# Two-layer feature-interaction network on eight cores: chunk 2's squares, its layer 0 and the splitting of w1 in another order at the head

### What does this kernel compute?

```python
x0 = h = inputs                                  # (1024, 32, 64)
for i in range(2):                               # W0 (128, 32*32), W1 (128, 64*32)
    z = einsum('bhd,bmd->bhmd', h, x0).reshape(batch, H * M, dim)
    out = relu(einsum('bcd,oc->bod', z, Ws[i]) + bs[i][None, :, None])
    if i == 0: h, final0 = out[:, :64], out[:, 64:]
    else:      final1 = out
result = sum(concatenate([final0, final1], axis=1), axis=-1)   # (1024, 192)
```

### Which lines change?

ScalarE rounds all four pieces of w1 before it takes up chunk 1's relu, and does part of chunk 2's work (squares, the high part of one layer-0 tile) before the rounding of group (1,0,2), with the sums of chunk 1 in two halves around it. GpSimd splits all of w1 before it takes any item. VectorE combines chunk 2's squares one item earlier. TensorE issues all of layer 0 of chunk 2 but its low parts and squares ahead of the low parts of group (1,0,1), and one of chunk 2's layer-0 tiles is split where it was plain. The diff:

```diff
--- before.py
+++ after.py
@@ -39,7 +39,7 @@
 
 
 
-L0_POOL_LOWS = [0, 0, 0, 1, 0, 1, 0, 1, 0, 1, 0, 1, 0, 1, 1, 0]
+L0_POOL_LOWS = [0, 0, 1, 1, 0, 1, 0, 1, 0, 1, 0, 1, 0, 1, 1, 0]
 
@@ -332,35 +332,43 @@
             high_w1(1)
             sums0(0, 0)
             sums0(0, 1)
-
-            for c in range(CHUNKS):
+            high_w1(2)
+            high_w1(3)
+
+            relu_h(1)
+            fetch_a(2)
+            high((1, 0, 1))
+            sums0(1, 0)
+            squares(2)
+            high((0, 2, 0))
+            square_highs(2)
+            high((1, 0, 2))
+            fetch_p(1, 0)
+            sums0(1, 1)
+            high((1, 0, 3))
+
+            for c in range(1, CHUNKS):
                 high((1, c, 0))
-                if c == 0:
-                    high_w1(2)
-                if c > 0:
-                    fetch_p(c, 1)
+                fetch_p(c, 1)
                 if c + 1 < CHUNKS:
                     relu_h(c + 1)
                 if c + 2 < CHUNKS:
                     fetch_a(c + 2)
                 high((1, c, 1))
-                if c == 0:
-                    high_w1(3)
                 if c + 1 < CHUNKS:
                     sums0(c + 1, 0)
                 if c + 1 < CHUNKS:
                     sums0(c + 1, 1)
-                if c > 0:
-                    relu1(c - 1)
+                relu1(c - 1)
                 if c + 2 < CHUNKS:
                     high((0, c + 2, 0))
                 high((1, c, 2))
                 if c + 1 < CHUNKS:
                     fetch_p(c + 1, 0)
-                if c + 2 > 1 and c + 2 < CHUNKS:
+                if c + 2 < CHUNKS:
                     squares(c + 2)
                 high((1, c, 3))
-                if c + 2 > 1 and c + 2 < CHUNKS:
+                if c + 2 < CHUNKS:
                     square_highs(c + 2)
             relu1(CHUNKS - 1)
 
@@ -380,9 +388,9 @@
                 pool.wait_ge(w1h_ready, i + 1)
                 nc.gpsimd.tensor_tensor(w1l[:, some], w1f[:, some], w1h[:, some].bitcast(F32), ALU.subtract).then_inc(w1l_ready, 1)
 
+            for i in range(GROUPS):
+                low_w1(i)
             for item in ORDER:
-                if item[0:2] == (1, 0):
-                    low_w1(item[2])
                 if pool_lows[item]:
                     some = slice(0, pool_lows[item])
                     pool.wait_ge(zh_ready, pool_count[item])
@@ -489,7 +497,9 @@
                     products1(c, i)
                 if in_place[before]:
                     low_place(before)
-                if ORDER[n - 3][0] == 0 and ORDER[n - 3][1] > 1:
+                if before == (0, 2, 0):
+                    low_squares(2)
+                elif ORDER[n - 3][0] == 0 and ORDER[n - 3][1] > 2:
                     low_squares(ORDER[n - 3][1])
                 if in_place[item]:
                     place_products(item)
@@ -634,6 +644,11 @@
             for item in ORDER[2:]:
                 wait_bank(item)
                 floats(item, highs(item))
+                if item == (1, 0, 1):
+
+                    continue
+                if item == (0, 2, 0):
+                    lows((1, 0, 1))
                 lows(item)
```

### What does the profiler show before the change?

The page is one execution under the profiler, slowest core; times in us unless marked ns, Lnnn a source line. Parts: engine busy times, 40 slices in busy tenths (PEclk is TensorE's granted clock), DMA queues, the critical chain, the costliest instruction groups (busy, mean ns, idle before and its releaser), DMA issues.

```text
span 262.6 us, 3076 instructions; the slowest of 8 cores (261.1 to 262.6 us)
## 1 busy us (share of the span) xinstructions
PE 250.0 (95%) x905; PEld 170.5 (65%) x905; DVE 230.3 (88%) x204; ACT 235.0 (89%) x486; POOL 234.5 (89%) x84
## 2 busy tenths in 40 slices
PE   1997889999999999999999999999999999999994
PEld 1443356675867767685867768586776758587772
DVE  1567988899999999999999999999999999988951
ACT  3685999999999999999999999999999999998921
POOL 1561999999999999998999899998999999899980
PEclk9999999999999999999999999999999999999999
DMA  6999329294662929476482828557381846043000
GB/s 140 310 266 275 84 62 219 92 208 142 135 226 65 223 88 200 149 153 203 107 224 70 228 98 183 176 126 235 77 234 61 190 162 147 13 99 71 0 0 10
DMA packets 12593, 37.76 MB, mean 144 GB/s; under 512 B 1440, under 2 KB 2016, under 8 KB 10784
## 3 DMA queue, kind: packets, MB, share of 16 engines
q1 hardware_dynamic: 12272, 37.20, 53.1%
q10 hardware_dynamic: 224, 0.23, 0.4%
q0 software_dynamic: 80, 0.13, 0.2%
HBM read 21.73 MB, written 0.10 MB: 83 GB/s over the span
## 4 chain that ended last, share of the span: by engine, by line
ACT 39%; issue 20%; PE 17%; POOL 12%; DVE 5%; DMA 4%; SPq 1%; ACTq 1%; DVEq 0%; POOLq 0%
ACT zh L286 11%; POOL zl L391 10%; ACT out L304 8%; ACT p_ps L316 7%; ACT zh L289 4%; PE out L596 4%; DMA w1f<-w 4%; PE out L583 3%; PE out L615 3%; PE out L582 3%; DVE sq L438 3%; ACT r L322 3%; ACT h L298 2%; DVE p_ps L460 2%; POOL w1l L381 2%
## 5 line engine op out<-in xcount | busy, mean ns | idle before, releaser
L391 POOL TENSOR_TENSOR zl<-z,zh 128x1536 fp32r<-128x1536 f32 (+2 forms) x70 | 223.7, 3247 | 10.7 <-ACT zh L286 10.2
L455 DVE TENSOR_TENSOR z<-p_ps,q_sb 128x1536 f32<-128x1536 f32 (+1 forms) x63 | 121.4, 1928 | 3.8 <-PE out L596 3.0
L286 ACT ACTIVATE zh<-z 128x1536 fp32r<-128x1536 f32 (+2 forms) x70 | 95.1, 1368 | 4.1 <-DVE z L455 3.9
L582 PE MATMUL out<-zh,w1h 128*128 128x512 f32 x185 | 73.2, 396 | 1.5 <-ACT zh L286 1.5
L583 PE MATMUL out<-zh,w1l 128*128 128x512 f32 x185 | 73.1, 395 | 0.0
L615 PE MATMUL out<-zl,w1h 128*128 128x512 f32 x185 | 61.4, 439 | 1.0 <-POOL zl L391 1.0
L615 PEld LDWEIGHTS out<-zl,w1h 128*128 128x128 f32 x185 | 34.7, 188 | 17.8 <-issue 8.9
L596 PE MATMUL out<-z,w0f 128*128 128x512 f32 x98 | 44.3, 592 | 0.0
L582 PEld LDWEIGHTS out<-zh,w1h 128*128 128x128 f32 x185 | 34.8, 188 | 11.3 <-issue 3.3
L583 PEld LDWEIGHTS out<-zh,w1l 128*128 128x128 f32 x185 | 34.8, 188 | 8.3
L304 ACT ACTIVATE out<-out,small_sb 64x64 f32<-64x64 f32 x128 | 35.1, 274 | 0.4
(11 more groups left out here) (59 smaller groups left out, 195.4 us busy)
## 6 DMA issues: line engine op xcount, KB each, us to landing
q_sb<-spread SPq DMA_DIRECT2D x14, 1280.0 KB, 9.6
p_sb<-h SPq DMA_DIRECT2D x60, 256.0 KB, 4.0
w1f<-w SPq DMA_DIRECT2D x4, 256.0 KB, 9.4
q_sb<-spread SPq DMA_DIRECT2D x1, 768.0 KB, 7.6
q_sb<-spread SPq DMA_DIRECT2D x1, 512.0 KB, 9.0
p_sb<-w SPq DMA_DIRECT2D x2, 128.0 KB, 5.6
p_sb<-w SPq DMA_DIRECT2D x1, 256.0 KB, 5.9
p_sb<-picks ACTq DMA_DIRECT2D x1, 160.0 KB, 3.0
```

Of the source, the lines that this page charges most:

```text
L286: nc.scalar.activation(zh[:, slot(item), some], z[:, slot(item), some], ACT.Copy).then_inc(zh_ready, 1)
L391: nc.gpsimd.tensor_tensor(zl[:, slot(item), some], z[:, slot(item), some], zh[:, slot(item), some].bitcast(F32), ALU.subtract).then_inc(zl ...
L455: nc.vector.tensor_tensor(z[:, slot(item), 0:n], p.unsqueeze(1).to_broadcast([P, n, N]), q[:, 0:n], ALU.mult).then_inc(z_ready, 1)
L582: nc.tensor.matmul(bank(item), wh[j], zh[:, slot(item), j], start=opens(item, j), stop=False)
```

### How fast was the old version?

| | |
|---|---|
| time, median of 3 runs | 264.34 us (264.22 to 264.51) |
| the profiled execution | 264.44 us, span of its slowest core 262.6 us |
| granted TensorE clock of the eight cores | 0.998 to 1.0 |
| busy: TensorE, ScalarE, GpSimd, VectorE | 250.0, 235.0, 234.5, 230.3 us |
| TensorE busy in 18 to 22, 22 to 26, 26 to 30, 30 to 35 us | 4.00, 2.53, 3.01, 3.96 us |
| GpSimd busy in 35 to 40, 40 to 50, 50 to 65 us | 5.00, 10.00, 15.00 us |

### What did the forecast say?

TensorE was taken to bound the kernel, without a gap from about 34 us to its last stage. GpSimd's 0.9 us earlier start plus 0.3 us of slack gave 264.3 - 1.2 = 263.1 us, between 262.0 and 264.1.

### What happened to the run time?

The edit hardly moved the run time (-0.39%).

The changed kernel takes 263.32 us against 264.47 us of the kernel before on the same chips (medians of 22 runs each). The ratio is 0.9961, 95% interval 0.9949 to 0.9974, which is 1.0 us off, from 0.7 to 1.3; the ratio leaves out one run of the kernel before and three of the changed one (281 to 298 us), in which some cores were granted a lower TensorE clock (0.87 to 0.97 in the changed kernel). The forecast was 263.1 us, in a range of 262.0 to 264.1.

A forecast was written before the change was run, and what follows sets the result against it.

The forecast's parts named there:

- TensorE alone would gain 2.2 us: TensorE, chunk 0 and layer 0 of chunk 2: both gaps go and the split tile saves matmul work, 2.2 us in all.
- two gaps of 1.0 us: TensorE's waits of 0.99 us for GpSimd's low parts of group 1 and 1.04 us for chunk 2's sum of squares.
- 0.17 us for the split tile: Layer-0 tile of chunk 2: three passes of 0.23 us for two of 0.43 save TensorE 0.17 us.
- GpSimd sets what is kept: GpSimd runs eleven ops without a pause from group 3, so TensorE keeps a lead of only 1.2 us.
- GpSimd's start on group 3 moves by 0.9 us: ScalarE hands group 3 over at about 33.5 us, so GpSimd starts it 0.9 us earlier than at 34.41.
- the split tile as 1.3 us of GpSimd's stretch and 0.6 us of ScalarE's: Before group 3: one tile of about 1.3 us enters GpSimd's busy stretch, and ScalarE gets 0.6 us of new work.
- the lead is cut at GpSimd's eighth op: Group 1 of chunk 2: the op ends at 60.0 us, TensorE takes it at 60.27; TensorE's lead there is 1.2 us.
- The 0.3 us: Slack at group 1 of chunk 2, between GpSimd's end at 60.0 us and TensorE's use at 60.27 us.
- 1.2 us came out: Whole kernel: the lead TensorE keeps, 0.9 + 0.3 = 1.2 us, comes off 264.3 us.
- the early roundings of w1 cost nothing: ScalarE's early roundings cost nothing, since it idles 1.36 us before 20.28 us.
- The way to the other side: ScalarE, 0.4 us later out of the head, feeds GpSimd later; extra tile never regained: 264.7 us; slower had chance 0.06.

### Why was the prediction right?

- **The main cause.** The change closes two gaps of TensorE in chunk 0, one for GpSimd's low parts of group 1 and one for the sum of squares of chunk 2. GpSimd, which comes only 0.84 us earlier, takes 1.0 us of that back in chunk 1, where TensorE now waits for it twice. Counted from the first matmul of layer 1, TensorE is 2.34 us ahead at the squares of chunk 2 (9.87 for 12.21 us), 1.36 at those of chunk 3 (26.25 for 27.61), and 1.16 at its last matmul (235.56 for 236.72). The time fell from 264.47 to 263.32 us.
- **That TensorE alone would gain 2.2 us** held in sum: 2.34. It was added up from two gaps of 1.0 us and 0.17 us for the split tile. On five of eight cores the gaps were 0.7 and 1.3 us; the sum is the same. The 0.17 us are not there: with the tile plain again the squares of chunk 2 came at 9.81 us, with it at 9.87. So the two gaps gave all of it.
- **That GpSimd sets what is kept** was the step that made the difference, and it held both ways. With GpSimd's splits of w1 put back between its items, it started group 3 of chunk 0 1.96 us later and the kernel took 265.6 us, slower than before. With one tile less for it in chunk 1, TensorE's lead at chunk 3 grew by 0.42 us, and the kernel took 263.02 us.
- **That GpSimd's start on group 3 moves by 0.9 us, when ScalarE hands that group over,** held: 0.84, and GpSimd idles 0.32 us for ScalarE just before. One term of it was wrong, the split tile as 1.3 us of GpSimd's stretch and 0.6 us of ScalarE's. With the tile plain again GpSimd started at 11.69 us all the same, and the kernel took 263.68 us, ratio 0.9962 for 0.9961. The tile fills idle time: VectorE's product of group 2 sets when ScalarE rounds group 2, and all that ScalarE hands over after it.
- **That the lead is cut at GpSimd's eighth op, group 1 of chunk 2, to 0.9 + 0.3 = 1.2 us,** named the wrong place and the wrong slack. Counted like that from group 3 of chunk 0, the lead is cut at the second and third op, in groups (1,1,0) and (1,1,1), by 0.50 us each; at the eighth nothing is lost. The 0.3 us were read from the listed start of the low parts, and TensorE was busy with the plain tile for 0.4 us more. So the slack in the kernel before was about 0.7 us, at the third op (it ends at 34.40 + 3 x 3.47 = 44.8 us, TensorE is free at 44.66 + 0.86 = 45.5) as at the eighth.
- **That 1.2 us came out** is therefore in part luck. GpSimd's 0.84 us and a slack of 0.7 allow 1.5 us. Behind (1,1,1) 1.38 us of it are there, as TensorE is slower right behind a wait (three low parts took 0.80 us there, 0.70 elsewhere). At the squares of chunk 3, a limit that the forecast did not name, another 0.1 us goes: TensorE's next matmul comes 0.34 us behind them, 0.25 before the change. At the last matmul 1.16 us are left, and the last 0.1 us is within what cores of one kernel differ by.
- **That the early roundings of w1 cost nothing** held, and they gain nothing by themselves: with them and GpSimd's early splits alone the kernel before stayed at a ratio of 1.0001, both gaps open. Neither half of the change works alone. GpSimd's earlier work only makes room; the early squares and the order use it. But of that order the part on TensorE was not needed: with the low parts of group 1 back ahead of layer 0, the kernel took 263.31 us. That order and the split tile were each taken back singly; the kernel without both was not run.
- **The way to the other side**, ScalarE 0.4 us later out of the head, is there in size (its rounding of group (1,1,1) starts 15.17 us after the first matmul of layer 1, 14.83 before), and cost at most the 0.1 us at the squares of chunk 3. It shows as the next limit once GpSimd is relieved: the squares of chunk 3 then held TensorE up by 0.42 us.

The Trainium skill, "GPSIMD Engine Reference", section 3.1, gives about 2.6 cycles an element for a two-input op and 4497 ns for 2048 elements. An estimate from that page for 1536 elements is 3.4 us; the trace has 3.48, 3% more.

The share of busy time did not tell the gain: TensorE's is 95% on the page before and 96% on the page after, while its work hardly changed. The Trainium skill, "Trainium Kernel Development and Optimization", section "Performance Expectations", calls matmul busy time a bad metric for how close a kernel is to roofline (the limit that the hardware sets), as matmuls are pipelined. The traces agree as far as they go: on the two cores compared above it is 250.8 us before and 250.9 after, though the last matmul comes 1.16 us earlier.

### What carries over to other kernels?

When a gap of the bounding engine is closed, look for the next engine that feeds it without a pause, and compare when each of its ops ends with when it is used: at most the shift of the feeder plus its smallest slack is gained, and not the gap. Take the slack to the moment when the bounding engine is free, from its starts and the length of its work, and not to a listed start. Count the times from an instruction behind the loading head, on a core that agrees with its neighbours, since the head varied from core to core by more than the change was worth. An op moved onto a busy engine costs nothing where that engine would have waited for a later input anyway.

### What did the hardware show that was not expected?

Two of GpSimd's w1 splits, of one shape, in the changed kernel, core 4, beside VectorE:

```profile
16.18 0.68 DVE L425 TENSOR_TENSOR h_split<-h,h_split 64x512 fp32r<-64x512 f32 x1 [4.52 <-ACT h L298]
16.74 2.40 POOL L389 TENSOR_TENSOR w1l<-w1f,w1h 128x512 fp32r<-128x512 f32 x1 [1.41 <-ACT w1h L255]
16.79 1.21 DVE L419 TENSOR_TENSOR z<-q_sb 128x1024 f32<-128x1024 f32 x1
...
19.97 1.28 POOL L389 TENSOR_TENSOR w1l<-w1f,w1h 128x512 fp32r<-128x512 f32 x1 [0.83 <-ACT w1h L255]
```

The first took 2.40 us and the other 1.28; the difference is about the 1.21 us of the VectorE product that reads both inputs from `q_sb`. All 16 cores of the two profiled executions show it, with 2.39 to 2.43 us. Beside products that read one input from `p_ps` no such stretching is seen. The Trainium skill, "SBUF — State Buffer", section "SBUF: two separate sides", says that a VectorE op with two SBUF inputs and a GpSimd op exclude each other for a whole instruction, whichever starts first. The sum of durations agrees. By the records GpSimd's op had started 0.05 us ahead of that product and yet was the one stretched. But VectorE's op before it, which reads both inputs from SBUF too, ran from 16.18 to 16.86 us, so VectorE was first; whether that is why GpSimd had to wait is not shown.

On single cores of some executions about 0.8 us is lost between the squares of chunks 3 and 4: with TensorE's order put back, 15.78 us on core 0 and 15.00 on core 1. The trace of core 0 shows why:

```profile
51.66 0.60 ACT L269 ACTIVATE a_ps<-q_sb 128x512 f32<-128x512 f32 x1 [0.97 <-DMA q_sb<-spread]
```

ScalarE waits 0.97 us for the fields of chunk 4, whose transfer was issued at 39.72 us and took about 11.9 us to land; VectorE's products and the sum of squares follow late, and TensorE waits for the squares. In the kernel before no core has this wait. There the transfer is issued 17.65 us after the first matmul of layer 1 and the copy starts at 29.03; in the changed kernel it is 18.00 and 28.85. So the change itself took 0.5 us of the time that the transfer has. In the profiled execution of the changed kernel the longest such wait is 0.11 us. With the split tile plain one core has 1.25 us, so it reaches the time now and then, as the slowest core counts.
